# Attention with an FP4 feed-forward block: V's bias, sums and weights put in another order

**Profiler page.** The page is one execution under the profiler, slowest core; times in us unless marked ns, Lnnn a source line. Parts: engine busy times, 40 slices in busy tenths (PEclk is TensorE's granted clock), DMA queues, the critical chain, the costliest instruction groups (busy, mean ns, idle before and its releaser), DMA issues.

```text
span 1642.6 us, 30116 instructions
## 1 busy us (share of the span) xinstructions
PE 1509.6 (92%) x10402; PEld 810.8 (49%) x10402; DVE 1199.4 (73%) x2778; ACT 1322.7 (81%) x1758; POOL 884.9 (54%) x679
## 2 busy tenths in 40 slices
PE   3477789999999999999999999999999999999765
PEld 2322224555555555555555555555555555555665
DVE  4565467777777777777777777877778777666886
ACT  1178879988899888998889998898988899999321
POOL 5645546666566665666656666666665664111210
PEclk9989989999999999999999999999999999999887
DMA  3312232222222222222222222222222221111100
GB/s 99 67 43 59 62 69 63 56 65 69 66 72 56 63 69 65 73 60 59 69 66 72 55 63 69 66 72 61 58 69 66 72 58 54 40 40 39 52 23 13
DMA packets 235239, 99.22 MB, mean 60 GB/s; under 512 B 158544, under 2 KB 226256, under 8 KB 235088
## 3 DMA queue, kind: packets, MB, share of 16 engines
q1 hardware_dynamic: 234656, 96.45, 22.8%
q10 hardware_dynamic: 432, 0.85, 0.2%
HBM read 38.01 MB, written 25.69 MB: 39 GB/s over the span
## 4 chain that ended last, share of the span: by engine, by line
PE 81%; DVE 6%; ACT 6%; issue 4%; DMA 1%; SPq 1%; POOL 0%; DVEq 0%; POOLq 0%; ACTq 0%
PE bank L395 34%; PE pv L387 25%; PE scores L372 15%; ACT prob L558 4%; PE bank L401 4%; PE bank L462 3%; DMA osum<-inverse_sums 1%; ACT qk L584 1%; DVE qk L229 1%; DVE h_v L706 1%; DVE h_am L697 1%; DVE h_v L711 0%; DMA prob<-in_qkv_wT 0%; DVE h_v L709 0%; ACT h_e L606 0%
## 5 line engine op out<-in xcount | busy, mean ns | idle before, releaser
L558 ACT ACTIVATE prob<-scores 128x1024 f32<-128x1024 f32 x1024 | 994.7, 1029 | 91.9 <-PE scores L372 90.5
L387 PE MATMUL pv<-prob,vbuf 128*32 128x512 f32 x4096 | 500.1, 606 | 0.0
L1012 POOL TENSOR_TENSOR rnorm<-ssqc,mhalf 128x32 f32<-128x32 f32 x64 | 363.8, 5684 | 5.4
L372 PE MATMUL scores<-qT,kT 64*128 64x512 f16 x2048 | 328.9, 385 | 38.1 <-ACT prob L558 36.4
L1026 POOL TENSOR_TENSOR ve<-mv,epsb 128x1 f32<-128x1 f32 x128 | 68.4, 534 | 439.1 <-DVE mv L810 374.9
L372 PEld LDWEIGHTS scores<-qT,kT 64*128 64x128 f16 x2048 | 80.3, 93 | 346.7 <-ACT prob L558 258.0
L387 PEld LDWEIGHTS pv<-prob,vbuf 128*32 128x32 f32 x4096 | 107.8, 110 | 260.1 <-issue 259.9
L229 POOL TENSOR_TENSOR qk<-rot_c,qk 128x512 f16<-128x512 f32 x112 | 131.6, 1197 | 178.1 <-ACT qk L584 178.1
L395 PE MATMUL bank<-wgu_hi,xqT_hi 128*128 128x352 f32 x512 | 193.1, 377 | 18.4 <-DVE xqT_lo L832 18.4
L395 PE MATMUL bank<-wgu_hi,xqT_lo 128*128 128x352 f32 x512 | 168.8, 330 | 0.0
L395 PE MATMUL bank<-wgu_lo,xqT_hi 128*128 128x352 f32 x512 | 168.0, 328 | 0.0
(11 more groups left out here) (84 smaller groups left out, 2673.9 us busy)
## 6 DMA issues: line engine op xcount, KB each, us to landing
attn_outT<-osb SPq DMA_DIRECT2D x64, 256.0 KB, 2.0
xT_s<-in_xT SPq DMA_DIRECT2D x64, 128.0 KB, 2.2
oraw<-attn_outT SPq DMA_DIRECT2D x128, 64.0 KB
osum<-inverse_sums SPq DMA_DIRECT2D x128, 64.0 KB
xb<-in_x SPq DMA_DIRECT2D x64, 128.0 KB, 2.5
out<-y SPq DMA_DIRECT2D x64, 128.0 KB, 1.9
h<-in_gate_up_w SPq DMA_DIRECT2D x11, 128.0 KB, 2.1
kT<-qk SPq DMA_TRANSPOSE x64, 3.2
```

The costliest lines, as they stand in the source:

```text
L372: last = pe.matmul(scores[:, p, ab, :], kT[rows, k_pair + p, j * P:(j + 1) * P], qT[rows, q_pair + p, :], start=True, stop=True, tile_posi ...
L387: last = pe.matmul(pv[r:r + 2 * HD, :], values, prob[:, (a * KB + j) % 3, hh, :], start=j == 0, stop=j == KB - 1, tile_position=(0, r))
L558: act.activation(prob[:, (a * KB + j) % 3, 2 * p:2 * p + 2, :], scores[:, p, :, :], ACT.Exp, scale=SM_SCALE).then_inc(S["act_exp"], 1)
L1012: pool.tensor_tensor(rnorm[:, t % 2, :], ssqc[:], mhalf[:].broadcast_to([P, 2 * H]), ALU.pow)\
```

**Timings so far.**

| what | before |
|---|---|
| time, median of 3 runs | 1645.63 us (1645.13 to 1648.1) |
| the profiled execution's own time | 1644.34 us |
| its span | 1642.6 us |
| TensorE busy | 1509.6 us (92%) |
| VectorE busy | 1199.4 us (73%) |
| ScalarE busy | 1322.7 us (81%) |
| GpSimd busy | 884.9 us (54%) |
| the chain that ended last, by engine | TensorE 81%, VectorE 6%, ScalarE 6%, issue 4% |

**Computes.**

```python
def attention(tokens):                       # (8, 1024, 256)
    qkv = tokens @ qkv_w.T + qkv_b           # q, k, v: 16 heads of 16
    q, k = rotate(q, sin, cos), rotate(k, sin, cos)
    q, k = q / max(norm(q), EPS), k / max(norm(k), EPS)
    attn = softmax(einsum('bhqd,bhkd->bhqk', q, k) * 16 ** -0.5)
    return einsum('bhqk,bhkd->bhqd', attn, v) @ out_w.T + out_b

def fp4_quant_dequant(x):                    # blocks of 16 along the last dimension
    scale = max(max(abs(xb)) / 6.0, 1e-12)
    xn = xb / scale
    return GRID[searchsorted(MID, abs(xn))] * sign(xn) * scale

def fp4_linear(x, w):
    return fp4_quant_dequant(x) @ fp4_quant_dequant(w).T

x = layernorm(x + attention(x))
h = silu(fp4_linear(x, w_gate)) * fp4_linear(x, w_up)    # 704 wide
out = layernorm(x + fp4_linear(h, w_down))
```

**Modification.** V's bias moves, in units 0 to 7, from behind the rotation to right behind normalising. In units 8 to 14 TensorE makes one half of the scores, then the sums of two steps before, then the other half. In the same units VectorE normalises ahead of the weights' work, and the copies of the weights' high parts move from ScalarE to VectorE. In all units the quantiser's scaling of the inverse by `BELOW` is folded into the product behind it, so it has seven steps in place of eight, and the calls are renumbered.

```diff
-        QUANT = ["reduce", "scale", "inverse", "below", "v", "t", "r", "out"]
+        QUANT = ["reduce", "scale", "inverse", "v", "t", "r", "out"]
...
-            def score(a, j):
+            def score(a, j, parts=(0, 1)):
...
-                for p in range(2):
+                for p in parts:
...
                 for m in range(KB // 2):
+                    if a is not None and u < C2:
+                        for j in (2 * m, 2 * m + 1):
+                            score(a, j, (0,))
+                            if j >= 2:
+                                output(a, j - 2)
+                            elif ap is not None:
+                                output(ap, KB - 2 + j)
+                            score(a, j, (1,))
+                            if j == 0:
+                                if u - 1 != W_LAST:
+                                    weight_transposes(earlier[1])
+                            if j == 4:
+                                qk_projection(ta, t3)
+                                weight_transposes(weights[0])
+                            if j == 5:
+                                attention_projection(t1)
+                            if j == 6:
+                                v_projection(ta)
+                                x_transposes(tq)
+                        if m == KB // 2 - 1 and u == W_LAST:
+                            weight_transposes(weights[1])
+                        continue
...
-            def weight_high(w):
...
-                if u - 1 != W_LAST:
-                    weight_high(earlier[1])
...
-                weight_high(weights[0])
...
-                if u == W_LAST:
-                    weight_high(weights[1])
                     elif k == 3:
-                        op = dve.tensor_scalar(am[:, 0:nb], am[:, 0:nb], BELOW, None, ALU.mult)
+                        waits_v()
+                        op = dve.scalar_tensor_tensor(blocks(v[:, 0:n]), blocks(src), BELOW, wide(am), ALU.mult,
+                                                      ALU.mult)
-                    elif k == 4:
-                        waits_v()
-                        op = dve.tensor_tensor(blocks(v[:, 0:n]), blocks(src), wide(am), ALU.mult)
...
-            def weight_low(w):
+            def weight_parts(w):
...
                     columns = slice((w - DC) * P, (w - DC + 1) * P)
-                    wait(dve, "act_wg", "hi", w - DC)
+                    wait(dve, "pe_wg", "t", w - DC)
+                    dve.tensor_copy(wgu_hi[:, :, columns], two_chunks(BC)).then_inc(S["vec_wg"], 1)
+                    wait(dve, "vec_wg", "hi", w - DC)
                     dve.tensor_tensor(wgu_lo[:, :, columns], two_chunks(BC), wgu_hi[:, :, columns], ALU.subtract)\
                        .then_inc(S["vec_wg"], 1)
...
                     normalise(before)
+                    add_v_bias(tb)
                     rotate_sine(tb)
                     split_x(ta)
                     if before is not None:
...
                         rotate_cosine(dve, tb)
                         rotate(dve, tb)
-                    add_v_bias(tb)
                     add_qk_bias(ta)
                     squared_norms(ta)
...
-                weight_quantize(weights[0], *range(5))
+                weight_quantize(weights[0], *range(4))
...
+                if u < C2:
+                    normalise(tb)
                 if u - 1 != W_LAST:
-                    weight_low(earlier[1])
-                weight_quantize(weights[0], *range(5, 8))
-                normalise(tb)
+                    weight_parts(earlier[1])
+                weight_quantize(weights[0], *range(4, 7))
+                if u >= C2:
+                    normalise(tb)
...
-                weight_low(weights[0])
+                weight_parts(weights[0])
                 xqT_parts(tq)
```

More of the change, by code:

```diff
@@ L155, in attention_and_fp4_ffn @@
             "act_xqT": ["hi"], "act_gate": ["t0", "t1"], "act_hT": ["a", "b"],
-            "act_wg": ["hi"], "act_wd": ["a", "b"],
             "vec_xs": ["lo"], "vec_qk": ["qk"], "vec_v": ["v"], "rot_s": ["rot_s"], "ssq": ["ssq"],
@@ L164, in attention_and_fp4_ffn @@
             "vec_c4": ["y", "stats", "aggr", "out"],
-            "vec_w": QUANT, "vec_wg": ["lo"], "vec_wd": ["a", "b"],
+            "vec_w": QUANT, "vec_wg": ["hi", "lo"], "vec_wd": ["hi_a", "hi_b", "a", "b"],
             "rot_c": ["rot_c"], "rot": ["rot"], "lo": ["lo_k", "lo_q"],
@@ L648, in _ @@
                 tq, t2, t3 = item(u, CQ), item(u, C2), item(u, C3)
-                weights, earlier = weights_of(u), weights_of(u - 1)
+                weights = weights_of(u)
                 if u < ATTN:
@@ L702, in quantize @@
                     elif k == 3:
-                        op = dve.tensor_scalar(am[:, 0:nb], am[:, 0:nb], BELOW, None, ALU.mult)
+                        waits_v()
+                        op = dve.scalar_tensor_tensor(blocks(v[:, 0:n]), blocks(src), BELOW, wide(am), ALU.mult,
+                                                      ALU.mult)
                     elif k == 4:
-                        waits_v()
-                        op = dve.tensor_tensor(blocks(v[:, 0:n]), blocks(src), wide(am), ALU.mult)
-                    elif k == 5:
                         waits_e()
                         op = dve.scalar_tensor_tensor(v[:, 0:n], e[:, 0:n], STEP_FLOOR, v[:, 0:n], ALU.max, ALU.add)
-                    elif k == 6:
+                    elif k == 5:
                         op = dve.scalar_tensor_tensor(v[:, 0:n], e[:, 0:n], STEP_FLOOR, v[:, 0:n], ALU.max,
@@ L910, in weight_low @@
                     columns = slice(w * P, (w + 1) * P)
[L911 to L916, removed]
+                    hi, lo = wdn_hi[:, :, columns], wdn_lo[:, :, columns]
+                    wait(dve, "pe_wd", "a", w)
+                    dve.tensor_copy(hi[:, 0:4, :], first_half(BB)).then_inc(S["vec_wd"], 1)
+                    wait(dve, "pe_wd", "b", w)
+                    dve.tensor_copy(hi[:, 4:IC, :], second_half(BC)).then_inc(S["vec_wd"], 1)
+                    wait(dve, "vec_wd", "hi_a", w)
+                    dve.tensor_tensor(lo[:, 0:4, :], first_half(BB), hi[:, 0:4, :], ALU.subtract)\
+                       .then_inc(S["vec_wd"], 1)
+                    wait(dve, "vec_wd", "hi_b", w)
+                    dve.tensor_tensor(lo[:, 4:IC, :], second_half(BC), hi[:, 4:IC, :], ALU.subtract)\
+                       .then_inc(S["vec_wd"], 1)
                 else:
                     columns = slice((w - DC) * P, (w - DC + 1) * P)
-                    wait(dve, "act_wg", "hi", w - DC)
+                    wait(dve, "pe_wg", "t", w - DC)
+                    dve.tensor_copy(wgu_hi[:, :, columns], two_chunks(BC)).then_inc(S["vec_wg"], 1)
+                    wait(dve, "vec_wg", "hi", w - DC)
                     dve.tensor_tensor(wgu_lo[:, :, columns], two_chunks(BC), wgu_hi[:, :, columns], ALU.subtract)\
@@ L959, in _ @@
                 ffn_residual(t4, 1)
+                ffn_residual(t4, 2)
                 quantize_x1(tq, 3)
-                ffn_residual(t4, 2)
-                quantize_x1(tq, 4)
                 gated(t2, 0, 0)
@@ L966, in _ @@
                 split_x(ta)
-                quantize_x1(tq, 5, 6)
+                quantize_x1(tq, 4, 5)
+                if u < C2:
+                    normalise(tb)
                 if u - 1 != W_LAST:
-                    weight_low(earlier[1])
-                weight_quantize(weights[0], *range(5, 8))
-                normalise(tb)
+                    weight_parts(earlier[1])
+                weight_quantize(weights[0], *range(4, 7))
+                if u >= C2:
+                    normalise(tb)
                 if u == ATTN:
@@ L976, in _ @@
                 invert_sums(a)
-                weight_quantize(weights[1], *range(5))
+                weight_quantize(weights[1], *range(4))
                 quantize_h(t2, 0, 1)
-                quantize_x1(tq, 7)
-                quantize_h(t2, 2, 3)
+                quantize_x1(tq, 6)
+                quantize_h(t2, 2)
                 hqT_parts(t3, 1)
-                quantize_h(t2, 4)
+                quantize_h(t2, 3)
                 attention_residual(t1, 0)
@@ L985, in _ @@
                 attention_residual(t1, 1)
-                weight_quantize(weights[1], *range(5, 8))
-                quantize_h(t2, 5)
+                weight_quantize(weights[1], *range(4, 7))
+                quantize_h(t2, 4)
                 second_norm(t4)
                 attention_residual(t1, 2)
+                quantize_h(t2, 5)
+                divide(t0)
                 quantize_h(t2, 6)
-                divide(t0)
-                quantize_h(t2, 7)
-                weight_low(weights[0])
+                weight_parts(weights[0])
                 xqT_parts(tq)
                 if u == W_LAST:
-                    weight_low(weights[1])
+                    weight_parts(weights[1])
         @block.gpsimd
```

**Predicted.** The prediction took TensorE as the limit over most of the span and expected gains only in the other three stretches. It summed 15 + 7 + 1.5 = 23.5 us less, giving 1622 us, range 1611 to 1634.

**Effect.** New time over old: 0.9768, so faster.

The kernel after takes 1607.7 us (median of 4 runs, 1606.62 to 1609.17) against 1645.38 us (median of 4 runs); the ratio is 0.9768, with a 95% interval from 0.9751 to 0.9785. That is 37.7 us less.

A forecast was written before the change was run, and what follows sets the result against it.

The forecast's parts named there:

- the term: Units 0 to 7: V's bias moved forward frees bank A earlier; 2.4 us less for each of six units, 1 for unit 1: 15 us.
- Nothing expected from unit 16 on: Where TensorE is the limit and the diff leaves its order from unit 15 on alone, no gain was expected.
- Units 8 to 14: ScalarE sets the pace, loses copies of 0.39 us and most of a 1.19 us wait; 1 us for each unit: 7 us.
- the strongest way to slower: Units 8 to 14: sums between the halves delay the second exponential, losing 28 us, time 1657 us; chance of slower overall 0.03.
- The last units: Last units without attention, quantiser on the chain: the dropped step costs about 0.2 us, seven times: 1.5 us less.

**Why the time fell by more than was predicted.**

**The main cause: V's bias.** More than half of the 37.7 us comes from units 0 to 7, where V's bias now stands right behind normalising: the start up to ScalarE's first copy of the attention's sums, of which there is one for each unit with attention, fell from 109.4 to 89.1 us. With the bias alone put back behind the rotation, the kernel after took 1627.5 us against 1607.7, 19.8 us more; with the bias alone moved, the kernel before took 1625.57 us against 1644.77, 19.2 us less. Before, V's result kept its PSUM bank until VectorE had done low parts and rotation, and the next QKV projection, which needs the bank, started every 10.16 us; after, every 7.02 us. The mechanism was predicted as it was; the term was too small. The prediction counted 15 us: it put three VectorE operations (V's bias, the sine product, the split of x) between V's projection and the next one, at no more than 0.74 us each, 2.2 us, and 0.2 us for handoffs. The three took 1.41 us in the chain of waits of the kernel after. The gap between V's projection and the next one, 4.81 us before, fell to 1.67 us, not to 2.4, so each of six units gained 3.1 us, and unit 1 gained 1.4. The bound of 0.74 us was that of an operation twice as wide (512 columns); V's bias (0.42 us) and the split of x (0.46 us) handle 256. An upper bound was used as the likeliest value. An estimate from the Trainium skill, page "VectorE: DVE Perf Modes", section "The TRN2 errata — SBUF-src ops pay a fixed extra latency per instruction", would be 0.42 us for 256 columns by its formula for fp32 additions, (N+151)/0.96 ns, which the page states as exact for 512 and 2048 columns. The trace agrees with the estimate: V's bias took 0.42 us here.

**Nothing expected from unit 16 on: wrong.** This is the step of the prediction that failed, and with 8.5 us it is the larger part of the 14.2 us by which the time fell more than was predicted; V's bias, 5.3 us above its term, is most of the rest. That TensorE is the limit there and that the change leaves its order alone was taken to mean that VectorE's work doesn't count. The units with all stages went from 22.77 to 22.50 us at the median, and the 56 units from the 8th to the 64th copy of the sums went from 1258.5 to 1250.0 us. TensorE was shown busy all the time and still waited in each unit for VectorE: its QKV projection reuses the bank from which VectorE takes the low part of h's second half, and the quantiser's scaling step, 0.19 us and its handoff, stood right ahead of that low part. With the step put back in the kernel after the units took 22.76 us again and the kernel 1615.2 us; with the step put back one place later, behind the low part, they took 22.49 us and the kernel 1609.9 us. So it was the step's place that counted, not VectorE's time. The dropped step was counted in the prediction, but only for the last units.

**Units 8 to 14: the size came out, in part by luck.** The prediction took 1 us for each of seven units, 7 us, from ScalarE's copies and its wait; the stretch of units 9 to 15 fell by 6.9 us, from 160.0 to 153.1. It didn't fall evenly. Three of its seven distances from copy to copy ran at a granted clock of 1.00 in both kernels: two went from 20.55 to 19.71 and 19.72 us, 0.8 us each, and the last, unit 15, stayed (21.33 and 21.28). Two others fell by 9.2 us together (25.96 and 27.36 to 21.00 and 23.08), while their granted clock was 0.87 and 0.81 before and 1.00 after, and another grew by 2.9 us (20.54 to 23.45) with the clock at 0.93 in place of 1.00. What moved the clock wasn't tried, so how much of the 6.9 us is the clock's is open. ScalarE's wait of 1.19 us for the normalised rows fell to nothing. With normalising put back behind the weights the two units of 19.7 us took 1.0 us more each, but the whole kernel only 1.9 us, which is within the scatter of its runs. The sums between the halves were named as the strongest way to slower; with the old order of sums the time was 1607.0 us, the same as 1607.7. The copies that left ScalarE weren't tried alone. With the quantiser's step put back the stretch was 2.9 us longer, at a granted clock of 0.95 against 0.98, so the step's share is open too.

**The last units: as predicted.** 1.5 us were predicted for the quantiser's step on the chain there, and 1.5 us came (the time behind the last copy of the sums went from 114.7 to 113.2 us); with the step put back it was 114.6 us.

**What to carry to other kernels.**

In an engine with a fixed program, the operation that frees a buffer for the limiting engine belongs at the first place where its input is there; where the limiting engine waits for that buffer, it pays for what stands ahead of the operation, however little it is (here a step of 0.19 us cost 0.26 us in each unit). Look for that also where the limiting engine is shown as fully busy, by comparing the starts of its instructions with the end of what releases them. When a gain is sized from rows, use the row of the same operation at the same width for the likeliest case, and an upper bound only for the range.

**What the runs showed of the hardware that was not expected.**

A TensorE that the profile shows as busy without a break can be waiting. These are stretches of two units of the kernel before and of the kernel after (start:end and length; then the busy time of TensorE, its weight loads, VectorE, ScalarE and GpSimd; then the granted clock, the DMA share and GB/s):

```profile
805.19:850.72 45.53, 45.48 (x327) 24.30 (x325) 34.63 (x84) 40.85 (x55) 29.02 (x23) 1.00 0.25 65
```

```profile
774.95:819.95 45.00, 45.00 (x326) 24.34 (x325) 34.35 (x80) 40.81 (x55) 28.86 (x23) 1.00 0.25 66
```

TensorE is busy for all but 0.05 us of the first and for all of the second, at the full granted clock, with the same work, and yet they are 0.53 us apart, 0.27 us for each unit: the wait in each unit lies under the modelled ends of the pipelined matmuls.

Two VectorE operations with two inputs in SBUF took about three times as long here when a GpSimd operation had started just ahead of them. The timeline of the kernel after in a unit of 23.10 us:

```profile
384.47 1.42 POOL L245 TENSOR_TENSOR rot_c<-rot_c,rot_s 128x512 f32<-128x512 f32 x1
...
384.69 1.48 DVE L711 SCALAR_TENSOR_TENSOR x_v<-x_e,x_v 128x256 f32<-128x256 bf16 x1
386.21 0.42 DVE L713 SCALAR_TENSOR_TENSOR x_v<-x_e,x_v 128x256 f32<-128x256 bf16 x1
```

The second VectorE operation, of the same kind and size, took 0.42 us; the first took 1.48 us and ended 0.28 us behind GpSimd's. In the kernel after, nine of the 48 units with all stages took over 0.3 us more than the median of 22.50. In each of the nine this operation or the split of x is stretched to between 1.23 and 1.49 us and ends 0.28 us behind GpSimd's product, and in none of the other 39 does either take more than 0.99. The nine hold 4.4 us above the median; in the kernel before one unit did, with 0.5 us. That is most of the difference between the 8.4 us that these 48 units gained and 48 times 0.27, or 13.0 us. A stretch is not always paid: VectorE's last product of the quantiser for x took 1.39 us in the units of 22.50 us, in place of 0.41. The Trainium skill, page "SBUF — State Buffer", section "Who interferes with whom", says that a VectorE instruction with two SBUF inputs contends with a GpSimd instruction that reads SBUF, that the shared ports are locked, and that the order of issue decides which of the two is blocked. The trace agrees, by the 1.48 us against 0.42 for the one that started later.
